# Attention: the row of maxima goes into the stack in one transfer on ScalarE's queue

**Trace summary.** The page is one execution under the profiler, slowest core; times in us unless marked ns, Lnnn a source line. Parts: engine busy times, 40 slices in busy tenths (PEclk is TensorE's granted clock), DMA queues, the critical chain, the costliest instruction groups (busy, mean ns, idle before and its releaser), DMA issues. The chain is left out here.

```text
span 1503.7 us, 33419 instructions
## 1 busy us (share of the span) xinstructions
PE 1198.0 (80%) x9398; PEld 901.1 (60%) x9399; DVE 962.3 (64%) x2795; ACT 599.3 (40%) x1399; POOL 730.9 (49%) x947
## 2 busy tenths in 40 slices
PE   1688888888878888699899967888886268999871
PEld 1466666666656665366566635766665167888640
DVE  3476776777677764765466625788865595777533
ACT  0255565555555554111244412434452103555310
POOL 4466666666666653002255447654321005555476
PEclk9898998999999998799999959999998557999996
DMA  9544454444544441700133311011000002334325
GB/s 200 124 115 108 119 125 111 110 120 117 122 115 113 120 122 38 260 4 13 26 83 77 71 40 29 20 51 30 15 15 15 29 0 53 75 79 75 61 52 153
DMA packets 119681, 120.57 MB, mean 80 GB/s; under 512 B 20400, under 2 KB 107456, under 8 KB 114592
## 3 DMA queue, kind: packets, MB, share of 16 engines
q1 hardware_dynamic: 110080, 99.86, 25.4%
q0 software_dynamic: 9536, 19.90, 7.0%
HBM read 72.89 MB, written 41.05 MB: 76 GB/s over the span
## 5 line engine op out<-in xcount | busy, mean ns | idle before, releaser
L586 DVE TENSOR_REDUCE neg_max<-s 128x2 f32<-128x512 f32 (+1 forms) x384 | 252.0, 683 | 105.7 <-PE s L302 105.3
L449 ACT ACTIVATE probs<-st 128x512 f32<-128x512 f32 x384 | 221.6, 593 | 191.1 <-PE st L323 182.2
L615 POOL TENSOR_SCALAR_AFFINE_SELECT probs<-probs 128x512 f32<-128x512 f32 x256 | 160.8, 637 | 181.1 <-ACT probs L449 180.8
L1073 POOL DMA_INDIRECT e_xs<-table,e_at x170 | 161.2, 948 | 133.1 <-DVE e_h L1185 60.9
L323 PE MATMUL st<-Qs,Ks 73*128 73x256 bf16 (+1 forms) x1024 | 160.3, 262 | 49.0 <-DMA Qs<-shift_rows 48.2
L302 PE MATMUL s<-Ks,Qs 128*128 128x128 bf16 (+1 forms) x1536 | 164.0, 234 | 36.8 <-DMA Qs<-q_parts 35.4
L1131 PE MATMUL e_gb<-e_gu,e_xsT 128*128 x522 | 181.0, 458 | 0.1
L302 PEld LDWEIGHTS s<-Ks,Qs 128*128 128x128 bf16 (+1 forms) x1536 | 124.7, 105 | 62.3 <-DMA Qs<-q_parts 23.7
L1168 ACT ACTIVATE e_gate<-e_gb,e_xs 128x128 f32<-128x128 f32 (+1 forms) x261 | 94.5, 398 | 113.4 <-PE e_gb L1131 113.2
L1179 DVE COPY e_hT<-e_hb 128x256 f32<-128x256 f32 x170 | 72.2, 424 | 82.3 <-PE e_hb L1140 81.8
L344 PE MATMUL o<-probs,V 128*32 128x256 f32 (+1 forms) x2048 | 116.2, 347 | 0.3 <-POOL probs L615 0.3
(11 more groups left out here) (212 smaller groups left out, 2377.2 us busy)
## 6 DMA issues: line engine op xcount, KB each, us to landing
Ks<-k_parts SPq DMA_DIRECT2D x96, 192.0 KB
Qs<-q_parts SPq DMA_DIRECT2D x64, 192.0 KB
e_sorted_y<-e_ys SPq DMA_DIRECT2D x41, 256.0 KB
Qs<-q_parts SPq DMA_DIRECT2D x32, 200.0 KB
k_parts<-parts SPq DMA_DIRECT2D x32, 192.0 KB, 2.1
q_parts<-parts SPq DMA_DIRECT2D x32, 192.0 KB, 2.4
table<-xn SPq DMA_DIRECT2D x32, 132.0 KB, 2.1
table<-xn SPq DMA_DIRECT2D x8, 528.0 KB, 3.8
```

What stands on the lines that cost most here:

```text
L449: nc.scalar.activation(probs[g][:, part * 512:(part + 1) * 512], st_bank[i % ST_BANKS][:, :], ACT.Exp, scale=scale).then_inc(exp_done, 1)
L586: nc.vector.tensor_reduce(by_tile[:, t, h1:h1 + nh], s_bank[i % S_BANKS][:, 0:nh * (t + 1) * P].rearrange("p (h k) -> p h k", h=nh), AX.X, ...
L615: nc.gpsimd.affine_select(out=tile, in_=tile, compare_op=ALU.is_ge, fill=0.0, base=0, pattern=[[0, GH], [1, P]], channel_multiplier=-1).th ...
L1073: nc.gpsimd.indirect_dma_start(out=xs[u][:, :], out_offset=None, in_=m.table, in_offset=bass.IndirectOffsetOnAxis(ap=at[c][:, u:u + 1], ax ...
```

**Old kernel.**

- time, median of 3: 1502.26 us (1498.38 to 1504.58)
- profiled execution: its own time, its span: 1505.44 us, 1503.7 us
- TensorE busy over the span: 1198.0 us (80%)
- VectorE, ScalarE, GpSimd busy: 962.3 (64%), 599.3 (40%), 730.9 us (49%)
- TensorE busy from 40 to 600 us: 465.32 of 560 us
- ScalarE busy from 40 to 600 us: 304.05 of 560 us
- TensorE's granted clock from 40 to 600 us: 0.92
- queue q1 (the transfers that the sync engine issues): 99.86 MB, 25.4% of 16 engines' span

**Reference program.**

```python
x = x + _L0_attn_ref(_layernorm(x, axis=-1), L0_attn_W_qkv, ...)
x = x + _L0_ffn_ref(_layernorm(x, axis=-1), ...)
x = x + _L1_attn_ref(_layernorm(x, axis=-1), ...)
x = x + _L1_ffn_ref(_layernorm(x, axis=-1), ...)

# _L0_attn_ref, per head
scores = jnp.einsum('bhqd,bhkd->bhqk', Q, K) / np.sqrt(D_HEAD)
attn = jax.nn.softmax(scores + causal, axis=-1)
O = jnp.einsum('bhqk,bhkd->bhqd', attn, V)
```

**Patch.** ScalarE itself issues, after it has copied a half's maxima into `shiftT`, one transfer from `shiftT` (16 partitions of 128 values) into row 72 of the stack. The DRAM rows, the two transfers of the sync engine and the semaphore between them are gone. ScalarE's next copy into `shiftT` waits for the landing in the stack instead of the landing in DRAM.

```diff
-    shift_rows = [nc.dram_tensor(f"shift_rows{i}", [H, T], BF16).ap() for i in range(NBUF)]
...
-    shift_out = [sem(ctx, f"shift_out{h}") for h in range(2)]
...
     def sync_program(sp):
-        def send_shift(j, c, lag, half):
-
-            b, p, n = seq(j, c, lag)
-            heads = slice(half * HALF, (half + 1) * HALF)
-            side_data(sp, j, c, f"shift{half}")
-            sp.dma_start(shift_rows[p][heads, :].rearrange("h (t k) -> (h t) k", t=TPB), shiftT[:, half, :]
-                         ).then_inc(shift_out[half], 16)
-            wait_alone(sp, shift_out[half], 16 * b + 16)
-            sp.dma_start(Qs[p][SHIFT_ROW:SHIFT_ROW + 1, heads, :].rearrange("p h t -> p (h t)"),
-                         shift_rows[p][heads, :].rearrange("(o h) t -> o (h t)", o=1)
-                         ).then_inc(shift_in[half][p], 16)
...
         def iteration(j, c):
-            if on(j, c, C):
-                send_shift(j, c, C, 1)
             if on(j, c, L):
...
-            if on(j, c, B):
-                send_shift(j, c, B, 0)
             if on(j, c, R):
...
     def scalar_program(act):
...
             if on(j, c, lag - 1):
-                act.wait_ge(shift_out[half], 16 * b)
+                _, pp, pn = seq(j, c, lag - 1)
+                wait_alone(act, shift_in[half][pp], 16 * pn + 16)
             nc.scalar.activation(shiftT[:, half, :], src[0:H, 0:P], ACT.Copy).then_inc(drained, 1)
+
+        def send_shift(j, c, lag, half):
+
+            b, p, n = seq(j, c, lag)
+            side_data(act, j, c, f"shift{half}")
+            heads = slice(half * HALF, (half + 1) * HALF)
+            act.dma_start(Qs[p][SHIFT_ROW:SHIFT_ROW + 1, heads, :].rearrange("p h t -> p (h t)"),
+                          shiftT[:, half, :]).then_inc(shift_in[half][p], 16)
...
                 if i == 2 and on(j, c, C):
                     copy_shift(j, c, C, 1)
+                if i == 3 and on(j, c, C):
+                    send_shift(j, c, C, 1)
+                if i == 8 and on(j, c, B):
+                    send_shift(j, c, B, 0)
```

**Effect.** The kernel now needs 1.3% more time.

The kernel after takes 1520.46 us (median of 4 runs, 1517.23 to 1521.96); the kernel before took 1501.47 us in the same comparison. The ratio is 1.0126, 95% interval 1.0109 to 1.0143: the change makes the kernel slower by 19 us.

The account below looks back on a forecast made before the run. The prediction took TensorE's wait for the row of maxima, then the stack loads, to bound the attention stage; 0.9 us over 31 iterations, 28 us, gave 1502 - 28 = 1474 us, between 1455 and 1494.

Parts of the forecast that it names:

- The wait for the row goes away: Attention stage, TensorE: the row's transfer lands in three or four microseconds, before its use, so about 1.5 us per iteration goes.
- What limits next: Attention stage: stack loads move only by half of a shorter iteration; part of the wait returns there, leaving 0.9 us gained.
- The clock: TensorE's granted clock in the attention stage: the prediction had no term for it and gave no size.
- The way to the other side: Attention stage: transfer lands as late as now, ScalarE's issues delay exponentials 0.6 us per iteration, about 1521 us; slower by over 0.5%: 0.06.
- The freed sync engine: Attention stage, sync engine: it can start the stack loads an estimated 0.3 to 0.6 us sooner, once the parts have landed.

**Why the prediction was wrong.**

The forecast was 1474 us, 28 us faster; measured were 1520 us, 19 us slower. The main cause: with the row of maxima early, TensorE no longer stands at the top of the iteration, before its first shifted scores, but in front of VectorE's `On` (the attention output scaled by its denominators), and the lower clock that comes behind this stall falls into the stretch in which only TensorE sets the pace. In 22 iterations this stretch, from the transposes of `On` to the next adding of the projection to X, grew from 153.7 to 188.9 us. Filling the stall with 1.1 us of useless transposes in each iteration took the kernel from 1520 to 1489.5 us. "First part" below is the rest of the iteration, ahead of those transposes.

- **The wait for the row goes away.** Right: 48.2 us became 0.2 us. The landing was forecast at three or four microseconds. Issued while no stack load (the split Q and K of a later sequence) ran, the small transfer landed after 1.7 to 2.5 us; issued behind the loads, after 4.3 to 6.6 us, mostly 0.1 to 0.6 us ahead of its use. Before, the second hop of such a half could not be issued until 7 us after the first. The Trainium skill, "DMA: Bandwidth & Descriptors", section "Queues, rings and completion order", says that each DMA engine takes turns between the queues that have work for it. The trace agrees: in the microsecond from 317 us, before the loads were through, both queues moved packets (8 of ScalarE's, 51 of the sync engine's), and the small transfer issued at 316.1 us, behind the loads issued from 311.2 to 313.1 us, landed 5.3 us later.
- **What limits next.** This step failed. The prediction took the stack loads as the next limit and, by that, let half of the gain through, 0.9 us per iteration. The next limit was GpSimd and VectorE: masks, two splits and a norm's deviation on GpSimd, then the first norm and `On` on VectorE. Waits for `On` rose from 10.2 to 49.9 us and those for the second norm from 0.7 to 20.7 us, while the waits for the stack outside the start fell from about 20 to about 10 us. The first part of the iteration therefore shrank only from 10.0 to 9.3 us. The trace of the kernel before had a hint: TensorE already waited 14 times for `On`, for 10.2 us, although it came there late, behind a stall of about 1.5 us at the top. With the first norm moved behind `On` the kernel took 1469.4 us, and there the wait for the stack loads was the longest, as forecast (37.3 us without the one at the start, which was 15.9 us).
- **The clock.** This term was missing, and it makes the sign. Before, slow stretches lay in the first part of the iteration (41.0 of 44.4 slow microseconds in 22 iterations), behind the stall at the top, where TensorE has slack; in two iterations laid side by side the first part took 9.58 us with such a stretch and 9.42 us without. After, 93.8 of 95.6 lie in the second part, where TensorE is busy throughout: from 153.7 to 188.9 us, 1.6 us per iteration longer. With -0.6 us in the first part that is about +1 us, over 22 iterations 21.4 us, against 19 us measured for the whole kernel. The Trainium skill, "TensorE: Matmul & The Clock Gate", section "A second HAM failure mode: psum-queue depth-cycling", tells of a clock that swings when TensorE idles for short moments between groups of matmuls; the trace agrees, the stalls here are at most 2.7 us long.
- **The way to the other side.** For the case that the kernel gets slower the prediction named 1521 us, by a transfer that lands as late as before and issues that delay the exponentials. It came near the measured time by luck, since the mechanism was another: the transfer was slowed by the loads, as it feared, but came in time. ScalarE's issue took 0.52 us instead of the 0.3 us assumed, but with both issues kept and the old stall put back the kernel fell to 1510.2 us, so they are not what costs the greater part of the 19 us. What they cost by themselves was not measured: of the 6.7 us by which that kernel lies over the kernel before on the same chip, some may be theirs.
- **The freed sync engine.** Expected to help a little by earlier loads. With its old order and blocking kept, but without TensorE's stall, the kernel took 1521.1 us: its freedom neither helped nor harmed measurably.

**What to carry to other kernels.**

Before taking away a stall, look for the wait that the stalled engine meets next, and lengthen it in thought by the time you save: a chain on other engines that was hidden becomes the limit. On TensorE also ask where in the loop the stall stands; here the same kind of stall was cheap ahead of a stretch that waits for others and dear ahead of one that is all matmuls. If a faster transfer loses, reorder the engine it now waits for before giving it up: here the pair of changes won 2.1% where neither did alone.

**What the runs showed of the hardware that was not expected.**

Adding 256 transposes that compute nothing used made the kernel 31 us faster, by keeping the granted clock in the stage at 0.96 instead of 0.88 (windows from 90 to 590 us). The same transposes placed behind the wait instead of ahead of it gave 1526.5 us, 37 us more (31 us by the ratios to the kernel before on each chip). And in the kernel after the iterations settled into a cycle of three, 17.7, 17.6 and 19.3 us, repeated eight times almost to the tenth, the long one being one that was slow for 6.8 us instead of 3.4 us. A 4 KB transfer from ScalarE's queue, which landed 1.7 us after its issue (median) when no stack load ran, took 5.0 us in the median behind 1.2 MB of stack loads on the other queue.
